# Disentangled attention: the p2c tables made six units ahead of the scores in place of five

### What is the reference?

```python
scores = jnp.einsum('bhqd,bhkd->bhqk', q, k) / scale
pos_k = (rel_embeddings @ Wk + bk).reshape(2 * ATT_SPAN, nH, d)
pos_k = jnp.transpose(pos_k, (1, 0, 2))
c2p_att = jnp.einsum('bhqd,hpd->bhqp', q, pos_k)
c2p = jnp.take_along_axis(c2p_att, jnp.broadcast_to(c2p_pos[None, None], (B, nH, S, S)), axis=-1)
p2c_att = jnp.einsum('bhkd,hpd->bhkp', k, pos_k)
p2c = jnp.take_along_axis(p2c_att, jnp.broadcast_to(p2c_pos[None, None], (B, nH, S, S)), axis=-1)
scores = scores + (c2p + jnp.swapaxes(p2c, -1, -2)) / scale
probs = jax.nn.softmax(scores, axis=-1)
ctx = jnp.einsum('bhqk,bhkd->bhqd', probs, v)
```

### What was edited?

Table B of a unit is made one step earlier, six units ahead of its scores. On all engines the products, the copies, the copies of the ends and the store of table B move to that step; the skewed reads and the fills stay where they are, and the loop over the steps begins one step sooner (step -6). The number of slots of every buffer and the loads of the groups stay as they were.

```diff
         SCALE = float(1.0 / np.sqrt(np.float32(D * 3)))
         LOWEST = 3.0e38
-        A_LEAD, B_LEAD, C2P_LEAD, P2C_LEAD = 4, 5, 2, 3
+        A_LEAD, B_LEAD, C2P_LEAD, P2C_LEAD = 4, 6, 2, 3
         MV = 32
```

### What does the profiler show before the change?

One profiled execution on the slowest core, in us unless ns is written; L12 is line 12 of the kernel. 1 busy time (PEld: TensorE's weight loads), 2 busy tenths in 40 slices (PEclk: granted clock), 3 DMA queues, 4 the chain that ended last, 5 costly groups with the idle time before them and its releaser, 6 DMA issues. The chain is left out here.

```text
span 2491.5 us, 47233 instructions
## 1 busy us (share of the span) xinstructions
PE 1875.5 (75%) x13556; PEld 1390.6 (56%) x13557; DVE 1630.6 (65%) x3986; ACT 990.1 (40%) x2034; POOL 1093.7 (44%) x1500
## 2 busy tenths in 40 slices
PE   6868888788878888888489998856236059999862
PEld 3436676666666666667357665434136038887531
DVE  8947777676767676777664553578746974444454
ACT  3436666565656565666132322333002013333100
POOL 4124455454545454554122221267750025555576
PEclk9978999999989998999799999888565569999976
DMA  4689999999999999999321100000002154447444
GB/s 156 213 255 337 329 327 329 298 348 303 340 291 347 297 340 314 325 344 335 114 89 51 51 34 1 0 0 1 0 0 71 66 186 156 153 152 144 119 129 122
DMA packets 298261, 465.05 MB, mean 187 GB/s; under 512 B 39404, under 2 KB 230620, under 8 KB 298076
## 3 DMA queue, kind: packets, MB, share of 16 engines
q1 hardware_dynamic: 267612, 392.20, 49.0%
q0 software_dynamic: 30464, 70.45, 11.0%
HBM read 241.11 MB, written 221.38 MB: 186 GB/s over the span
## 5 line engine op out<-in xcount | busy, mean ns | idle before, releaser
L965 DVE CUSTOM_DVE_ANT_0 c2p<-bank,c2p 128x512 f32<-128x512 f32 x512 | 351.2, 686 | 186.7 <-PE bank L861 178.0
L923 ACT ACTIVATE c2p<-c2p,neg_max 128x512 f32<-128x512 f32 x512 | 371.8, 726 | 10.9 <-DVE neg_max L965 10.9
L974 DVE COPY probsT<-bank 128x512 f32<-128x512 f32 x512 | 351.0, 686 | 6.3 <-PE bank L871 5.9
L938 ACT COPY a_stage<-bank 128x320 f32<-128x320 f32 (+1 forms) x512 | 211.6, 413 | 357.0 <-PE bank L830 316.0
L871 PE MATMUL bank<-ident,c2p 128*128 128x128 f32 x2048 | 319.1, 279 | 2.5 <-ACT c2p L923 2.2
L2162 POOL DMA_INDIRECT p_x_tile<-y_d,p_token x160 | 152.0, 950 | 283.5 <-POOLq L1863 162.4
L842 PE MATMUL bank<-tab,k 96*128 96x320 bf16 (+1 forms) x512 | 160.7, 314 | 142.4 <-DVE b_stage L917 70.5
L871 PEld LDWEIGHTS bank<-ident,c2p 128*128 128x128 f32 x2048 | 259.8, 145 | 12.4 <-issue 4.5
L861 PE MATMUL bank<-ident,p2c 128*128 128x128 f32 x1280 | 234.3, 282 | 0.0
L792 POOL COPY end_c2p<-a_stage 128x4 f32<-128x4 f32 (+1 forms) x128 | 25.0, 195 | 397.3 <-ACT a_stage L938 312.2
L917 DVE COPY b_stage<-bank 128x288 f32<-128x288 f32 (+1 forms) x256 | 119.6, 467 | 108.1 <-PE bank L842 58.0
(11 more groups left out here) (270 smaller groups left out, 3939.5 us busy)
## 6 DMA issues: line engine op xcount, KB each, us to landing
p2c_d<-b_stage SPq DMA_DIRECT2D x64, 640.0 KB, 9.0
c2p_d<-a_stage SPq DMA_DIRECT2D x64, 640.0 KB, 7.1
p2c_d<-b_stage SPq DMA_DIRECT2D x64, 576.0 KB, 8.2
c2p_d<-a_stage SPq DMA_DIRECT2D x64, 576.0 KB, 7.2
p2c<-p2c_d SPq DMA_DIRECT2D x256, 144.0 KB, 6.4
c2p<-c2p_d SPq DMA_DIRECT2D x256, 144.0 KB, 6.5
o_sorted_d<-p_o_pair SPq DMA_DIRECT2D x80, 256.0 KB, 2.3
p_w_all<-in_experts SPq DMA_DIRECT2D x4, 3072.0 KB, 21.3
```

The lines of the kernel that those rows point to most:

```text
L923: act.activation(c2p[:, w % 4, j, :], c2p[:, w % 4, j, :], ACT.Exp, bias=neg_max[:, w % 2, j:j + 1], scale=-1.0).then_inc(exp_done, 1)
L938: act.copy(staged(a_stage, wa % 2, wa % TPB)[:, j, :], bank[A_BANK][:, 0:width(wa % TPB)]).then_inc(a_copied, 1)
L965: dve.tensor_tensor_reduce(c2p[:, w % 4, j, :], bank[S_BANKS[(HB * w + j) % 3]][:], c2p[:, w % 4, j, :], -SCALE, LOWEST, ALU.add, ALU.min, ...
L974: dve.tensor_copy(probsT[:, wp % 2, j], bank[T_BANKS[j % 2]][:].rearrange("p (k q) -> p k q", k=TPB)).then_inc(probsT_copied, 1)
```

### What were the times without the change?

| | us |
|---|---|
| median of 3 runs | 2510.02 (2505.76 to 2510.49) |
| the profiled execution | 2493.13, span 2491.5 |
| the 128 units of the first attention, in the profile | about 190 to 1140 |

### Faster or slower?

Change in run time: +8.2%.

| | before | after |
|---|---|---|
| median, us | 2501.28 (10 runs) | 2704.43 (10 runs, 2698.59 to 2714.45) |
| the profiled execution, span | 2491.5 | 2700.1 |

The ratio is 1.0819, with a 95% interval of 1.0791 to 1.0846: the kernel is 203 us slower. Its time lies outside the range that was given (2560 to 2700 us).

A forecast was written before the change was run, and what follows sets the result against it. It took the stage as bound by the engines (TensorE, VectorE) and DMA together. A 6.4 us stop less the old 1.8 us is 4.6 us, 3.7 kept a group, times 31 is 115 us: 2625 us, range 2560 to 2700.

The forecast's parts named there:

- this wait: Table B's first product of a group, in step 4m+2, waits for all the group's loads; 1.8 us each time before.
- the length of the stop: TensorE stops about 6.4 us in every group, product due near 649.3, loads landing about 655.7; 4.6 us net.
- what is won back behind a stop: Steps behind the stop shrink their 1.3 us waits for scores as transfers run ahead; 3.7 of 4.6 us a group kept.
- the clock: A clock that falls in the stops would add to the loss; no size given, but the range leans that way.
- their stores come late: In the step of the stop the stores come late, and DMA idles for a few us.
- 7.4 us a step: First attention: 128 units in some 945 us, given as the time of one step.
- What the longer lead was expected to give: Skewed reads of p2c find their table stored a step earlier, so SyncE's 69.9 us of waiting for that store go.
- The counter-case of the prediction: DMA alone bounds the stage, backlog kept through stops, SyncE's 69.9 us partly gained: 2490 us; chance of faster 0.03.

### Why the direction was right and the size wrong

**The main cause.** Table B (the table of the keys) of a group's first unit waits on a semaphore that counts the loads of the group's keys and queries. Made one step earlier, it meets the last quarter of the queries, which GpSimd issues only in that same step; TensorE stops for 8.8 us in each of 31 groups (271.8 us in the page's line of that product; 1.8 us a stop before). A group is four units, and a unit takes a step. With the change kept and table B waiting for the keys alone, which are all that it reads, the kernel took 2485 us, against 2704 us with the change as it is and 2500 us before. This was foreseen: the prediction named this wait, its place in the step, and a slower kernel. It gave 2625 us, with a range up to 2700; the kernel took 2704.

**The step that failed first: the length of the stop.** It was put at 6.4 us, from loads that land near 655.7 us in the trace of before and a product due near 649.3 us. The measured stop is 8.8 us. The landing was right: after the change the product starts 6.9 us behind the issue of the first of the three loads (629.36 to 636.25), and 655.7 is 6.6 us behind the same issue before (649.12). The due time was set 2.3 us too late. The scores at 647.16 were taken for the first of the step, and table B's first product was put one us ahead of the one at 650.32. These are TensorE's lines of the kernel before around it:

```profile
645.76 0.31 PE L842 MATMUL bank<-tab,k 96*128 96x320 bf16 x1
645.90 0.33 PE L856 MATMUL bank<-k,q 96*128 96x384 bf16 x1
...
647.03 0.29 PE L842 MATMUL bank<-tab,k 96*128 96x288 bf16 x1
647.16 0.32 PE L856 MATMUL bank<-k,q 96*128 96x384 bf16 x1
```

Table B's product changes its width from 320 to 288 columns at 647.03: that is the first of another unit, so the step begins with the scores at 645.90, and those at 647.16 are of its second batch. From 647.03 to 655.7 are 8.7 us, the measured stop. The error of 2.3 us comes 31 times: 71 us of the 88 by which the forecast loss of 115 us fell short of 203.

**The step that failed second: what is won back behind a stop.** The prediction took 0.9 us a group off the stop, on the argument that VectorE's waits of 1.3 us for the scores would shrink as transfers ran ahead, and it gave the clock no term. VectorE's waits did not shrink: 1.33 us in the mean after, 1.30 before. What shrank were TensorE's own short waits for the copies of the tables. First, from the kernel before, the page's lines of tables B and A and table B's wait for its copies on VectorE between 200 and 1080 us; then, from the kernel after, the page's busy times, the same wait, and the page's line of table A:

```profile
L842 PE MATMUL bank<-tab,k 96*128 96x320 bf16 (+1 forms) x512 | 160.7, 314 | 142.4 <-DVE b_stage L917 70.5
...
L830 PE MATMUL bank<-tab,q 96*128 96x320 bf16 (+1 forms) x512 | 158.2, 309 | 13.0 <-ACT a_stage L938 12.7
...
PE bank L842 <- DVE b_stage L917: 58.4, 117, 1.8
```

```profile
PE 1913.9 (71%) x13556; PEld 1418.5 (53%) x13557; DVE 1627.4 (60%) x3986; ACT 995.7 (37%) x2034; POOL 1095.3 (41%) x1500
...
PE bank L842 <- DVE b_stage L917: 27.3, 98, 0.4
...
L830 PE MATMUL bank<-tab,q 96*128 96x320 bf16 (+1 forms) x512 | 160.7, 314 | 0.5 <-ACT a_stage L938 0.5
```

Over the whole program table B's wait fell from 70.5 to 42.1 us and table A's idle time from 13.0 to 0.5 us, 41 us together, or 1.3 us a group. Against that the same 13556 matmuls kept TensorE busy for 1913.9 us in place of 1875.5, with a mean granted clock of 0.839 in place of 0.878: 38 us, or 1.2 us a group, lost. Net of the old wait the stop is 8.8 - 1.8 = 7.0 us, and a group became 37.7 - 31.3 = 6.4 us longer, so 0.6 us came back on net; what the two terms leave of it, 0.5 us, is not accounted for. By the same count with the median times, 203 / 31 = 6.5 us. The predicted 0.9 us lies near that by luck: the wait that it named gave nothing, another gave more, and the clock, which was left out, took about as much away. The stop also holds up the step's tables, so that their stores come late: at one stop the DMA engines carried next to nothing between 640.0 and 643.5 us, in a stage whose DMA share was 1.04 before. That part was foreseen.

**How the two errors add up.** With a stop of 8.7 us and the same 0.9 us won back the sum would have been 31 x (8.7 - 1.8 - 0.9) = 186 us, or 2696 us. Reading that one line rightly would have brought the forecast to within a tenth of the measured loss. (The prediction's 7.4 us a step is too short as well, 31.3 / 4 = 7.8 us, but no term of its sum used it.)

**What the longer lead was expected to give.** The prediction noted that SyncE's waits for the stored table B (69.9 us) would go, and they went. They made the whole kernel no faster: with the wait for the keys alone, the kernel took 2477 us with table B five units ahead and 2485 us with six, although SyncE waited 94.5 us for the store in the first and not at all in the second. The extra step at the start takes some 7 us of that, so a small gain inside the stage stays possible. The prediction's sum gave the item no term, which fits.

**The counter-case of the prediction, that the DMA engines keep a backlog and hide the stops,** was half right for short stops. With the last quarter of the queries issued a step earlier the stops were 3.7 us in the mean, 114.9 us in all, and cost 58 us; the DMA share was still 1.02. The further 157 us of stop that the change has cost 161 us, and the share fell to 0.89. Both costs include what the falling clock takes. So half of the short stops was hidden, and nothing of what the long ones add. That a backlog of transfers sets the border is a reading that fits these shares and the one empty stretch; it wasn't tested by itself.

**The clock.** It stood at 0.50 (1.2 GHz) from 631 to 640 us around one stop, over TensorE's first four us of work. With the change kept and the stop filled by transposes that nothing uses, the granted clock over 200 us rose from 0.85 to 0.94 and the kernel took 2677 us against 2704. So the clock has a part of some 27 us in the loss that shows; TensorE's busy time had grown by 38 us with the change. The prediction named the clock as a reason for a longer time but left it out of the sum.

The Trainium skill, in "Perfetto Trace Analysis", section "Optimization Strategy", says to find the gap on the engine, then the semaphore that it waits on and the instruction that updates it, and to look at the dataflow in the source. The trace agrees that the answer lies there: the releaser of the product is `q_stack_d`, a tensor of queries, while the product's own operands are `tab` and `k`. The Trainium skill, in "TensorE: Matmul & The Clock Gate", section "Step-by-step: what each phase is for", says that matmuls stay in program order and only weight loads are pulled ahead. The trace agrees: in the stop from 631 to 636 us TensorE starts no matmul at all, and the next scores, which don't read table B, start at 636.47, behind it.

### What carries over to other kernels?

Moving work a step earlier also moves it against every load that it waits for: list the semaphores of the moved instructions, find when the last increment of each is issued, and measure the stop from where the instruction would stand in its own step, with a change of its shape as the mark of the step's first line. A semaphore that counts more than the instruction reads is a hidden deadline; splitting it took 219 us from the kernel with table B six units ahead (2704 to 2485) and 23 us from the one with five (2500 to 2477). A short wait that already stands before an instruction (1.8 us here) says that there is no slack to move it: a step earlier it becomes that wait plus up to a step (7.8 us here; the stop was 8.8 us).

### What was not expected of the hardware?

TensorE's first 3.9 us of work behind a stop of 8.8 us (636.25 to about 640) ran at the granted clock of 0.50, 1.2 GHz, and a product of 288 columns took 0.42 us there against 0.30 us at 2.4 GHz. With 6.3 us of the stop filled by transposes and only 2.1 us left empty, the clock was still at 0.50 from 628 to 630 us, 2 us after the work had begun again. The price was small beside the stop: about 0.9 us a group was won by the filling.
